# Layer norm by halves, keys and queries first in the score banks, and four early MLP chunks of three token tiles

## What was changed

Opening: statistics, inverse deviation and normalising go by halves of two token tiles. The last three low parts of the context move from GpSimd to VectorE, and ScalarE's order of high parts changes. The first keys and queries go to banks 0 and 1, the score banks, in functions of their own, with other orders of terms; three matmuls of ones stand in the middle of the keys' first term. The wake-up matmuls of ones are 30 instead of 24, and the constants are loaded ahead of the context. MLP: four early chunks instead of two, scaled for their three token tiles by themselves; the columns of the last tile follow as strips; the matmuls of ones behind them are 6 instead of 10. The chunks go to banks 4, 5, 0, 1, and what is turned for the maxima to banks 2, 6, 3, 7.

```diff
-WAKE, WARM = 24, 10
+WAKE, WARM, FIRST_WARM = 30, 6, 3
...
-EARLY, EARLY_TOKENS = 2, 3
+EARLY, EARLY_TOKENS = 4, 3
+EARLY_COLS, LATE_COLS = slice(0, EARLY_TOKENS * P), slice(EARLY_TOKENS * P, S)
...
-        up_acc, misc, up_spread_acc = banks[:, 4:4 + UP_BANKS], banks[:, 7], banks[:, 3]
-        max_acc = [banks[:, b] for b in range(MAX_BANKS)]
+        misc, up_spread_acc = banks[:, 7], banks[:, 3]
+        up_acc, max_acc = [banks[:, b] for b in (4, 5, 0, 1)], [banks[:, b] for b in (2, 6, 3, 7)]
...
+            if n in (nth("K", 0), nth("Q", 0)):
+                return banks[:, n - nth("K", 0)]
...
-            return up_acc[:, f % UP_BANKS]
+            return up_acc[f % UP_BANKS]
...
+            sp.dma_start(consts[:], consts_dram).then_inc(consts_in, 16)
             sp.dma_start(ct_raw[:, 0:2], half_ct[:, 0:2]).then_inc(ct_in[0], 16)
             load_block(0)
-            sp.dma_start(consts[:], consts_dram).then_inc(consts_in, 16)
             sp.dma_start(ct_raw[:, 2:4], half_ct[:, 2:4]).then_inc(ct_in[1], 16)
...
-            pool.wait_ge(var_done, 1)
-            pool.tensor_tensor(rstd[:], var_eps[:], minus_half[:], ALU.pow).then_inc(rstd_done, 1)
-            for c in range(1, DC):
-                context_tokens_low(c)
+            for half in range(2):
+                ts = slice(2 * half, 2 * half + 2)
+                pool.wait_ge(var_done, half + 1)
+                pool.tensor_tensor(rstd[:, ts], var_eps[:, ts], minus_half[:, ts], ALU.pow).then_inc(rstd_done, 1)
...
-            for c in range(DC):
-                if c == 2:
-                    split_high(0)
+            def context_tokens_high(c):
                 act.wait_ge(ct_in[c // 2], 16)
                 act.copy(ctH[:, c], ct_raw[:, c]).then_inc(ct_high, 1)
+
+            context_tokens_high(0)
+            context_tokens_high(1)
+            high_part("X", 0)
+            high_part("X", 1)
+            split_high(0)
+            high_part("X", 2)
+            high_part("X", 3)
+            context_tokens_high(2)
+            context_tokens_high(3)
             act.wait_ge(consts_in, 16)
             act.mul(bq8[:], bq_sb, float(DK) ** -0.5).then_inc(bias_scaled, 1)
-            for t in range(TC):
-                high_part("X", t)
-                if t == 0:
-                    split_high(1)
+            split_high(1)
...
+            act.wait_ge(up_spread, EARLY_TOKENS)
+            act.copy(up_scale[:, EARLY_COLS], up_spread_acc[:, EARLY_COLS]).then_inc(up_part_done, 1)
             round_w2(W2_SIGNS[3])
             copy_xqT(3)
             act.wait_ge(up_spread, TC)
-            act.copy(up_scale[:], up_spread_acc).then_inc(up_scale_done, 1)
+            act.copy(up_scale[:, LATE_COLS], up_spread_acc[:, LATE_COLS]).then_inc(up_scale_done, 1)
...
-            for t in range(TC):
-                dve.wait_ge(x_in[t // 2], 16)
-                ins = dve.bn_stats(stats[:, t], x_sb[:, t])
-            ins.then_inc(stats_done, 1)
-            wait_apart(dve, stats_done, 1)
-            for t in range(TC):
-                ins = dve.bn_aggr(mean_var[:, t], stats[:, t])
-            ins.then_inc(mean_done, 1)
-            dve.wait_ge(mean_done, 1)
-            dve.tensor_scalar(var_eps[:], mean_var[:, :, 1], LN_EPS, float(DK), ALU.add, ALU.mult).then_inc(var_done, 1)
-
-            dve.wait_ge(ct_high, 1)
-            dve.tensor_tensor(ctL[:, 0], ct_raw[:, 0], ctH[:, 0].bitcast(F32), ALU.subtract).then_inc(ct_low, 1)
-            dve.wait_ge(rstd_done, 1)
-            for t in range(TC):
-                dve.tensor_scalar(xn_in[:, t], x_sb[:, t], mean_var[:, t, 0:1], rstd[:, t:t + 1], ALU.subtract, ALU.mult).then_inc(xn_done, 1)
-            for t in range(TC):
-                low_part("X", t)
+            def context_tokens_low(c):
+                dve.wait_ge(ct_high, c + 1)
+                dve.tensor_tensor(ctL[:, c], ct_raw[:, c], ctH[:, c].bitcast(F32), ALU.subtract).then_inc(ct_low, 1)
+
+            def spread_of(half):
+
+                ts = slice(2 * half, 2 * half + 2)
+                dve.wait_ge(x_in[half], 16)
+                for t in range(2 * half, 2 * half + 2):
+                    ins = dve.bn_stats(stats[:, t], x_sb[:, t])
+                ins.then_inc(stats_done, 1)
+                wait_apart(dve, stats_done, half + 1)
+                for t in range(2 * half, 2 * half + 2):
+                    ins = dve.bn_aggr(mean_var[:, t], stats[:, t])
+                ins.then_inc(mean_done, 1)
+                dve.wait_ge(mean_done, half + 1)
+                dve.tensor_scalar(var_eps[:, ts], mean_var[:, ts, 1], LN_EPS, float(DK), ALU.add, ALU.mult).then_inc(var_done, 1)
+
+            def normalise_tokens(half):
+                wait_apart(dve, rstd_done, half + 1)
+                for t in range(2 * half, 2 * half + 2):
+                    dve.tensor_scalar(xn_in[:, t], x_sb[:, t], mean_var[:, t, 0:1], rstd[:, t:t + 1], ALU.subtract, ALU.mult).then_inc(xn_done, 1)
+
+            spread_of(0)
+            spread_of(1)
+            normalise_tokens(0)
+            normalise_tokens(1)
+            context_tokens_low(0)
+            context_tokens_low(1)
+            low_part("X", 0)
+            low_part("X", 1)
+            context_tokens_low(2)
+            context_tokens_low(3)
+            low_part("X", 2)
+            low_part("X", 3)
             low_part("K", 0)
...
+            def scale_early(f):
+                dve.wait_ge(early_done, f + 1)
+                tile = hidden(f)[:, EARLY_COLS]
+                dve.tensor_tensor(tile, tile, up_scale[:, EARLY_COLS], ALU.mult).then_inc(early_scaled, 1)
+
+            dve.wait_ge(up_part_done, 1)
+            for f in range(EARLY):
+                scale_early(f)
+
             def scale_hidden(f):
                 dve.wait_ge(up_done, f + 1)
                 if f == 0:
                     dve.wait_ge(up_scale_done, 1)
-                dve.tensor_tensor(hidden(f), hidden(f), up_scale[:], ALU.mult).then_inc(hidden_done, 1)
+                cols = LATE_COLS if f < EARLY else slice(0, S)
+                dve.tensor_tensor(hidden(f)[:, cols], hidden(f)[:, cols], up_scale[:, cols], ALU.mult).then_inc(hidden_done, 1)
...
-            def project_first(kind):
-
-                n = nth(kind, 0)
-                acc = task_bank(n)
-                pe.wait_ge(task_low, previous_on_bank(n))
-                (aH, aL), (bH, bL) = weights[kind], (xnH, xnL) if kind == "Q" else (ctH, ctL)
-                for i, (a, b) in enumerate(((aH, bH), (aH, bL), (aL, bH))):
-                    if i != 1:
-                        pe.wait_ge((weight_high, None, weight_low)[i], nth_block(kind, 0))
-                    for c in range(DC):
-                        if i < 2 and kind == "K":
-                            pe.wait_ge((ct_high, ct_low)[i], DC if i else c + 1)
-                        if i < 2 and kind == "Q" and c == 0:
-                            pe.wait_ge((task_high, task_low)[i], nth("X", TC - 1))
-                        mm = pe.matmul(acc, a[:, c], b[:, c], start=(i == 0 and c == 0), stop=(i == 2 and c == DC - 1))
+            def project_first_keys():
+
+                n = nth("K", 0)
+                acc, (aH, aL) = task_bank(n), weights["K"]
+                pe.wait_ge(weight_high, nth_block("K", 0))
+                for c in range(DC):
+                    if c == DC // 2:
+                        for _ in range(FIRST_WARM):
+                            pe.matmul(banks[:, 3, 0:P], ones[:], ones[:], start=True, stop=True)
+                    pe.wait_ge(ct_high, c + 1)
+                    pe.matmul(acc, aH[:, c], ctH[:, c], start=(c == 0), stop=False)
+                pe.wait_ge(weight_low, nth_block("K", 0))
+                for c in range(DC):
+                    pe.matmul(acc, aL[:, c], ctH[:, c], start=False, stop=False)
+                for c in range(DC):
+                    pe.wait_ge(ct_low, c + 1)
+                    mm = pe.matmul(acc, aH[:, c], ctL[:, c], start=False, stop=(c == DC - 1))
+                mm.then_inc(task_done, 1)
+
+            def project_first_queries():
+
+                n = nth("Q", 0)
+                acc, (aH, aL) = task_bank(n), weights["Q"]
+                pe.wait_ge(weight_high, nth_block("Q", 0))
+                pe.wait_ge(task_high, nth("X", TC - 1))
+                for c in range(DC):
+                    pe.matmul(acc, aH[:, c], xnH[:, c], start=(c == 0), stop=False)
+                pe.wait_ge(task_low, nth("X", TC - 1))
+                for c in range(DC):
+                    pe.matmul(acc, aH[:, c], xnL[:, c], start=False, stop=False)
+                pe.wait_ge(weight_low, nth_block("Q", 0))
+                for c in range(DC):
+                    mm = pe.matmul(acc, aL[:, c], xnH[:, c], start=False, stop=(c == DC - 1))
                 mm.then_inc(task_done, 1)
...
-            project_first("K")
-            project_first("Q")
+            project_first_keys()
+            project_first_queries()
...
```

(10 more changed lines are left out.)

## The computation

```python
# x, ctx: (8, 512, 512) float32; 16 heads of 64; MLP width 2048
x = x + tanh(g_xattn) * cross_attention(layernorm(x), ctx)       # Wq, Wk, Wv with bias for q and k and v; Wo
def bit_linear(x, w):                    # both sides quantised
    xq = round(x * s) / s,  s = 127 / max(|x|) per token, clipped to -128..127
    wq = round(w * r) / r,  r = 1 / mean(|w|) of the whole w, clipped to -1..1
    return xq @ wq.T
h = bit_linear(layernorm(x), w1)         # 512 -> 2048
h = depthwise_conv1d(h, 3 taps over the tokens) + conv_b
x = x + tanh(g_ffn) * bit_linear(silu(h), w2)                    # 2048 -> 512
```

## The kernel as it stood

| | us |
|---|---|
| timed runs | 264.63, 277.88, 277.96 (median 277.88) |
| the profiled execution's own time | 262.65 |
| its span (the slowest core; the cores lie between 257.8 and 260.8) | 260.8 |
| TensorE busy | 238.0 (91%) |
| VectorE busy | 205.2 (79%) |
| ScalarE busy | 194.3 (74%) |
| GpSimd busy | 151.0 (58%) |

### Its profile

The page is one execution under the profiler, slowest core; times in us unless marked ns, Lnnn a source line. Parts: engine busy times, 40 slices in busy tenths (PEclk is TensorE's granted clock), DMA queues, the critical chain, the costliest instruction groups (busy, mean ns, idle before and its releaser), DMA issues.

```text
span 260.8 us, 4296 instructions; the slowest of 8 cores (257.8 to 260.8 us)
## 1 busy us (share of the span) xinstructions
PE 238.0 (91%) x1422; PEld 185.2 (71%) x1422; DVE 205.2 (79%) x353; ACT 194.3 (74%) x401; POOL 151.0 (58%) x181
## 2 busy tenths in 40 slices
PE   8289998999999999999999998998998788869795
PEld 8288776788788778788788786897886534349341
DVE  0782688889889797979697989878766599997954
ACT  1273688988979967978978888688767599981480
POOL 0386416834635756756976847969544176670570
PEclk9869999999999999999999999999999999988999
DMA  6996243584635760333343100759000000000004
GB/s 138 291 291 190 80 161 94 159 275 120 202 124 148 232 183 25 111 112 103 104 123 120 40 0 3 235 209 361 4 0 4 0 0 0 0 3 0 0 0 161
DMA packets 14069, 28.73 MB, mean 110 GB/s; under 512 B 1632, under 2 KB 1760, under 8 KB 13536
## 3 DMA queue, kind: packets, MB, share of 16 engines
q1 hardware_dynamic: 14048, 28.47, 34.7%
HBM read 27.41 MB, written 1.05 MB: 109 GB/s over the span
## 4 chain that ended last, share of the span: by engine, by line
PE 62%; DVE 13%; ACT 12%; issue 5%; POOL 3%; DMA 3%; SPq 0%; ACTq 0%; DVEq 0%; POOLq 0%
PE banks L1099 14%; PE banks L1152 7%; PE banks L1092 7%; PE banks L1230 6%; PE banks L1143 6%; PE banks L1366 5%; PE banks L1212 4%; PE banks L1213 4%; DMA x_sb<-in_x 3%; ACT probs L592 2%; PE banks L1117 2%; DVE conv L1026 2%; ACT conv L751 2%; PE banks L1178 1%; POOL conv L529 1%
## 5 line engine op out<-in xcount | busy, mean ns | idle before, releaser
L469 POOL TENSOR_SCALAR probs<-probs,inv_sum 128x512 f32<-128x512 f32 x60 | 41.2, 700 | 52.3 <-DVE inv_sum L844 52.3
L592 ACT ACTIVATE probs<-banks,neg_max 128x512 f32<-128x512 f32 x60 | 40.9, 695 | 7.0 <-DVE neg_max L839 6.9
L851 DVE TENSOR_TENSOR ptL<-banks,ptH 128x512 fp32r<-128x512 f32 x62 | 39.7, 681 | 2.5 <-ACT ptH L606 1.9
L606 ACT CAST ptH<-banks 128x512 fp32r<-128x512 f32 x62 | 33.5, 591 | 10.5 <-PE banks L1152 10.3
L839 DVE TENSOR_REDUCE neg_max<-banks 128x2 f32<-128x1024 f32 x32 | 38.6, 1215 | 2.8 <-PE banks L1143 2.8
L1152 PE MATMUL banks<-consts,probs 128*128 128x128 f32 x240 | 31.7, 274 | 1.1 <-DVE ptL L851 1.1
L1152 PEld LDWEIGHTS banks<-consts,probs 128*128 128x128 f32 x240 | 27.5, 140 | 5.8 <-issue 2.6
L529 POOL TENSOR_TENSOR conv<-conv,left_tap 128x511 f32<-128x511 f32 x15 | 19.0, 1268 | 13.1 <-DVE conv L1026 13.1
L1092 PE MATMUL banks<-wVH,acts 128*128 128x256 f32 x128 | 23.8, 287 | 0.4 <-DVE w_inv L866 0.4
L1212 PE MATMUL banks<-ptH,vHL 128*128 128x512 f32 x56 | 22.7, 405 | 0.2 <-ACT ptH L606 0.2
L1213 PE MATMUL banks<-ptL,vHL 128*128 128x512 f32 x56 | 22.0, 393 | 0.0
(11 more groups left out here) (163 smaller groups left out, 613.5 us busy)
## 6 DMA issues: line engine op xcount, KB each, us to landing
prep<-in_w SPq DMA_DIRECT2D x48, 256.0 KB, 3.3
stage<-in_wk SPq DMA_DIRECT2D x8, 256.0 KB, 4.1
stage<-in_wq SPq DMA_DIRECT2D x8, 256.0 KB, 4.0
stage<-in_wv SPq DMA_DIRECT2D x8, 256.0 KB, 3.4
stage<-in_wo SPq DMA_DIRECT2D x8, 256.0 KB, 4.0
act_out<-in_w SPq DMA_DIRECT2D x2, 1024.0 KB, 7.9
act_q<-in_w SPq DMA_DIRECT2D x2, 1024.0 KB, 8.5
x_sb<-in_x SPq DMA_DIRECT2D x2, 512.0 KB, 6.8
```

What stands on the lines that cost most here:

```text
L469: pool.tensor_scalar(tile, tile, inv_sum[:, u % 2, q:q + 1], 1.0, ALU.mult, ALU.mult).then_inc(probs_done, 1)
L592: act.activation(probs_tile(u, q), scores[:, u % 2, q], ACT.Exp, bias=neg_max[:, u % 2, q:q + 1], accum_out=row_sum[:, u % 2, q:q + 1]).th ...
L606: act.copy(pt_tile(ptH, u, q), turned[:, q]).then_inc(pt_high, 1)
L851: dve.tensor_tensor(pt_tile(ptL, u, q), turned[:, q], pt_tile(ptH, u, q).bitcast(F32), ALU.subtract).then_inc(pt_low, 1)
```

## Timing with the edit

New time over old: 0.9841, so faster.

| | before | after |
|---|---|---|
| timed runs | 264.48 to 264.63 us (median 264.61) | 258.94 to 260.24 us (median 259.88) |
| ratio, after to before | | 0.9841 (95% interval 0.981 to 0.9872) |
| span of the profiled execution (slowest core) | 260.8 us (core 7) | 257.2 us (core 4) |

A forecast was written before the change was run, and what follows sets the result against it. The prediction took a chain of waits, not an engine, to set the opening's pace; 1.5 us from the opening and 0.3 us from the MLP made 1.8 us off 264.63, so 262.8 us, range 260.5 to 276.5 us.

The forecast's parts named there:

- normalising starts near 10.6 us instead of 12.23, by halves: Opening: the first half's inverse deviation runs under the second half's statistics, so normalising starts near 10.6 us instead of 12.23.
- the normalising, 3.81 us long, ends near 14.4 us: Opening, VectorE: normalising the token tiles keeps its 3.81 us and, started near 10.6 us, ends near 14.4 us.
- six more wake-up matmuls keep the clock up, and the transposes end near 14.9 us: Opening, TensorE: six more wake-up matmuls should keep the clock up, so the transposes end near 14.9 us instead of 17.5.
- three more low parts on VectorE hold up the queries, so that 1.5 us remain: Opening: three added context low parts, 0.69 us each, delay the queries; of 2.6 us, 1.5 remain and stay through attention.
- The term of the opening: Opening's share of the forecast gain: the queries end 1.5 us earlier, and this stays through the attention.
- the early scaling in the MLP brings 0.3 us: MLP: scaling three quarters of four chunks, 1.9 us, fills VectorE's 1.54 us of idle time and gains 0.3 us.
- both steps together: MLP: first chunk out some 0.15 us earlier, third waiting less behind the first's right tap; together 0.3 us.
- Within 2%: Whole kernel: time within 2% of before, chance 0.84; faster by over 2% 0.12, slower by over 2% 0.04.
- the range's lower bound of 260.5: Whole kernel: the low end of the forecast range, 260.5 to 276.5 us.
- The upper part of the range, to 276.5 us: Whole kernel: covers the earlier upper level of times, about 277.9 us, less the same gain.

## Afterwards

### Why the prediction was right in direction and too small

- **Main cause.** It is the order of work in the opening: operations that wait for a later transfer no longer stand, in an engine's program order, ahead of token work that is ready. With the context's first low part put back ahead of the normalising, and nothing else, the changed kernel took 262.3 us instead of 259.9: of the 4.2 us gained, 2.4 are lost again (2.7 by the ratios to the kernel before, 0.9944 and 0.9841). The gain that is left, a ratio of 0.9944, is about what the new MLP gives by itself, so that without this one operation's place the rest of the new opening brings next to nothing. The place is needed, but by itself not enough: in the kernel before with halves, the same operation behind the normalising gave nothing more (0.9939 against 0.9941). There TensorE waited for the constants of the transposes, and ScalarE for the context's second half, ahead of the tokens' high parts; the changed kernel moved both. That these two waits made the difference is read from traces and not tested. The new opening alone gave 3.5 us (ratio 0.9867), the new MLP alone 1.3 us (0.9952, by 0.3 to 2.2 us).
- **Step: normalising starts near 10.6 us instead of 12.23, by halves.** The time was right (10.31 us on the slowest core), the reason was not, so that the agreement is in part luck: it needed the low part's new place, which was in the change and not in the argument. Halves alone gave 0.6% only, as VectorE then waited for the context's low part on all eight cores, which stands ahead of the normalising and which the prediction overlooked. The row of the kernel before that named GpSimd's inverse deviation as what VectorE waited for was no accident of that core: it ended the wait on six of the eight cores, and the low part on two. The low part was the next wait in line, and it became the last one as soon as the first was shortened.
- **Step: the normalising, 3.81 us long, ends near 14.4 us.** This is the step that failed most plainly. The duration was carried over, though the change takes GpSimd's work away from beside it: four tiles took 2.0 us on all eight cores of the changed kernel, and 2.85 to 5.88 us in the five kernels in which the context's low part stood ahead of it and GpSimd was at work. On the slowest core of the changed kernel they ended at 12.5 us. The page "SBUF — State Buffer" of the Trainium skill, section "Who interferes with whom", says that VectorE's tensor_scalar can take a port pair which it shares with GpSimd, and that the second to issue is blocked until the first is done; by that rule, the traces agree: 0.50 us a tile alone, 1.45 us beside operations of 1.26 to 1.46 us that followed each other closely on GpSimd.
- **Step: six more wake-up matmuls keep the clock up, and the transposes end near 14.9 us.** They ended at 13.2 us at a clock of 1.00. But 30 instead of 24 in the kernel before changed nothing (ratio 1.0001), and 24 in the changed one cost nothing measurable (0.982). What went with the kept clock was less idle time of TensorE ahead of the transposes, 0.16 us against 5.65 us on the slowest cores. With the context's first low part ahead again it was 3.74 us on the slowest core, and the transposes took 3.65 us as before, in spite of 30 wake-up matmuls. Idle time alone doesn't settle it: in that execution one core kept the clock after 2.93 us of it, and another lost it after 2.55.
- **Step: three more low parts on VectorE hold up the queries, so that 1.5 us remain.** The term of the opening was mis-sized: 1.5 us forecast, 3.5 timed with the new opening alone (2.3 to 4.8 by its interval), 2.3 on the slowest cores of the two traces. VectorE had the room, as the normalising became 1.8 us shorter; and the move keeps GpSimd quiet. By itself the move gave 0.2%, within its interval of nothing; GpSimd's low part of the key weights then fell beside the normalising, and four tiles still took 2.9 us. How much of the gain it carries in the changed kernel wasn't tried. That the gain then stays through the attention was right on the slowest cores: 173.4 us from the first scores to the last token tile's attention, before and after.
- **The slowest core.** The prediction argued from one execution. With the old opening the first scores of the slowest core began at 26.1, 29.5 and 28.7 us in three executions, with the new one at 23.8, 24.9 and 24.6. In the timed runs the slowest core's span lay 1.7 to 2.3 us above the median core's before the change and 0.8 us after it. So the changed kernel also takes away scatter, and the metric counts the slowest core.
- **Step: the early scaling in the MLP brings 0.3 us.** The trace shows 0.5 us (35.0 to 34.5 us from the last tile's attention to the last tap) at 1.95 us for the early scaling against the 1.9 forecast. The first chunk's right tap came 0.17 us earlier, where 0.15 was forecast, and the third's 0.47, where both steps together were put at 0.3. The mechanism was right and the size somewhat low; the timed 1.3 us includes 0.5 in its interval.
- **Direction and range.** Within 2% was the likeliest case and came about, at 1.6%; 262.8 us was forecast and 259.88 measured, 0.6 us below the range's lower bound of 260.5, for which no working was given. A gain of 1.8 us was forecast and one of 4.2 us came. The direction rested on the sooner normalising, which came for a reason that the argument left out, and on the early scaling, which was sound. The sum was too small for the opening's term. The upper part of the range, to 276.5 us, wasn't needed: six runs of the changed kernel lie between 258.94 and 260.24 us.

### What to carry to other kernels

Where an opening is a race of several transfers, go through each engine's program order and look for an operation that waits for a late transfer ahead of one whose inputs are there: here halves, a sooner load and more wake-up work together gave little as long as one such wait stood. Such an operation need not be the last wait in today's trace: shorten that one, and the next in line takes its place. Look at all cores, as each has a different transfer land last. And when a change moves work off a neighbour engine, don't carry over the duration of what ran beside it.

### What the runs showed of the hardware

- VectorE's tensor_scalar of 128x512 float32 from SBUF to SBUF: 0.50 us with GpSimd idle, 1.45 us with GpSimd in tensor_tensor operations nearly all the time. VectorE's own tensor_tensor on the context, 0.69 us, took 1.76 us once beside GpSimd.
- GpSimd's power of 128x4 values took 1.03 or 1.04 us, and 1.33 to 1.55 us on the cores on which VectorE's low part of the context had begun ahead of it; of 128x2 values 0.70 to 0.72 us, and 0.94 us beside VectorE's normalising.
- TensorE's granted clock between 12 and 18 us was under 1.00 on 7 of 8 cores of the kernel before, where the transposes began at 11.8 to 13.8 us, and 1.00 on all eight of the changed kernel, where they began at 9.5 to 11.1 us. With the first low part ahead again it fell on three cores, on the worst to 0.56 over the stretch, after 3.74 us of idle time.
- In the last MLP chunks the clock fell on 5 of 8 cores in one kernel and on none in another with the same MLP code, for 0.9 us. Why is left open.
- Transfers land at different times on different cores: in one execution the context's second half came at 12.4 to 14.1 us.
